# Degrees from the sum of a count table's three tiles: eight products of ones in place of 24

**Profiler page.** How to read it: one execution, slowest core, us unless ns; L and a number is a source line. 1 busy time by engine, 2 the same in 40 slices (tenths; PEclk the granted TensorE clock), 3 DMA queues, 4 the chain that set the end, 5 groups by cost and what they waited for, 6 DMA issues and landing times.

```text
span 755.0 us, 10566 instructions
## 1 busy us (share of the span) xinstructions
PE 741.2 (98%) x3740; PEld 645.2 (85%) x3740; DVE 382.6 (51%) x810; ACT 296.8 (39%) x469; POOL 397.4 (53%) x265
## 2 busy tenths in 40 slices
PE   8999999999999999999999999999999999999994
PEld 6999999998777788888888888888888888888883
DVE  6699995446379938642242423241332423232975
ACT  5573333334469833643233233232232332324312
POOL 2046887874677833364454444544544544445941
PEclk9999999999999999999999999999999999999998
DMA  8974444546210345843233233232232232224302
GB/s 320 416 310 124 138 137 144 136 116 202 57 1 1 87 138 158 343 141 113 89 107 111 85 109 110 84 111 107 87 111 95 100 111 89 106 83 168 112 28 84
DMA packets 36055, 97.58 MB, mean 129 GB/s; under 512 B 12150, under 2 KB 13943, under 8 KB 35510
## 3 DMA queue, kind: packets, MB, share of 16 engines
q1 hardware_dynamic: 26064, 92.42, 34.0%
q0 software_dynamic: 9616, 4.61, 4.4%
q10 hardware_dynamic: 342, 0.13, 0.1%
HBM read 89.59 MB, written 7.55 MB: 129 GB/s over the span
## 4 chain that ended last, share of the span: by engine, by line
PE 97%; DMA 1%; DVE 1%; issue 0%; SPq 0%; ACT 0%; POOLq 0%; POOL 0%; DVEq 0%
PE bank L1246 27%; PE bank L1248 27%; PE bank L1247 27%; PE bank L1502 5%; PE bank L1499 4%; PE bank L1330 2%; PE bank L1344 2%; PE bank L1268 2%; DMA raw<-weights 1%; PE bank L1463 1%; PE bank L1562 0%; PE bank L1436 0%; SPq L417 0%; ACT w_hi L631 0%; DVE logit_b L1037 0%
## 5 line engine op out<-in xcount | busy, mean ns | idle before, releaser
L500 POOL TENSOR_TENSOR w_lo<-raw,w_hi 128x1024 fp32r<-128x1024 f32 x84 | 208.8, 2488 | 213.7 <-ACT w_hi L646 181.9
L646 ACT ACTIVATE w_hi<-raw 128x1024 fp32r<-128x1024 f32 x100 | 105.8, 1058 | 202.9 <-PE bank L1248 197.1
L1248 PE MATMUL bank<-w_hi,mean_lo 128*128 128x512 f32 x378 | 148.3, 392 | 0.0
L1247 PE MATMUL bank<-w_lo,mean_hi 128*128 128x512 f32 x378 | 148.2, 392 | 0.0
L1246 PE MATMUL bank<-w_hi,mean_hi 128*128 128x512 f32 x378 | 147.0, 389 | 0.0
L1186 DVE TENSOR_TENSOR bank<-bank,rcount 128x384 f32<-128x384 f32 x64 | 36.3, 566 | 199.0 <-PE bank L1502 198.7
L550 POOL DMA_INDIRECT count_table<-found,place_at x51 | 86.1, 1688 | 46.9 <-DMA count_table<-found,place_at 39.3
L1248 PEld LDWEIGHTS bank<-w_hi,mean_lo 128*128 128x128 f32 x378 | 70.9, 188 | 14.9
L1247 PEld LDWEIGHTS bank<-w_lo,mean_hi 128*128 128x128 f32 x378 | 70.9, 188 | 13.7
L1246 PEld LDWEIGHTS bank<-w_hi,mean_hi 128*128 128x128 f32 x378 | 71.0, 188 | 13.4
L899 DVE TENSOR_TENSOR w_lo<-raw,w_hi 128x1024 fp32r<-128x1024 f32 x51 | 62.4, 1224 | 16.1 <-ACT w_hi L646 7.8
(11 more groups left out here) (217 smaller groups left out, 1403.8 us busy)
## 6 DMA issues: line engine op xcount, KB each, us to landing
raw<-weights SPq DMA_DIRECT2D x137, 512.0 KB, 3.2
count_table<-nothing SPq DMA_DIRECT2D x8, 576.0 KB, 14.2
a_hi<-count_table SPq DMA_DIRECT2D x1, 4608.0 KB, 14.4
ahead<-weights SPq DMA_DIRECT2D x4, 512.0 KB, 15.2
keys_b<-key_row POOLq DMA_DIRECT2D x1, 1728.0 KB, 15.7
raw<-weights SPq DMA_DIRECT2D x6, 256.0 KB, 8.3
keys_a<-key_row POOLq DMA_DIRECT2D x1, 1536.0 KB, 11.1
x<-x_nat SPq DMA_DIRECT2D x1, 1536.0 KB, 7.3
```

The costliest lines, as they stand in the source:

```text
L500: g.tensor_tensor(w_lo[:, s], raw[:, s], w_hi[:, s], ALU.subtract).then_inc(lo_split, 1)
L646: a.activation(w_hi[:, s], raw[:, s], ACT.Copy).then_inc(hi_split, 1)
L1247: mm(dst, l_hi, r_lo, start=False, stop=False)
L1248: return mm(dst, l_lo, r_hi, start=False, stop=stop)
```

**Timings so far.**

| | before |
|---|---|
| time, median of 3 runs | 758.54 us (757.8 to 759.69) |
| profiled execution: its time / its span | 756.71 us / 755.0 us |
| TensorE busy (matmul) | 741.2 us, 98% of the span |
| VectorE busy | 382.6 us, 51% |
| ScalarE busy | 296.8 us, 39% |
| GpSimd busy | 397.4 us, 53% |
| chain of waits, share on TensorE | 97% |
| mean granted TensorE clock | 0.995 |

**Computes.**

```python
def _L1_gnn_ref(x, edge_index, edge_type, weight, root, bias, w_gate, b_gate):
    ...                                            # _rgcn:
        msgs = x[src]
        out = x @ root + bias
        for r in range(weight.shape[0]):           # 8 relations
            mask = (edge_type == r).astype(x.dtype)
            sums = jax.ops.segment_sum(msgs * mask[:, None], dst, num_segments=n)
            cnt = jax.ops.segment_sum(mask, dst, num_segments=n)
            mean = sums / jnp.maximum(cnt, 1.0)[:, None]
            out = out + mean @ weight[r]
    u = _rgcn(x, edge_index, edge_type, weight, root, bias)
    z = jnp.concatenate([u, x], axis=1) @ w_gate + b_gate
    return jnp.tanh(u) * z + x * (1.0 - z)
x = _layernorm(x + attention(x, ...))              # x1, 384 x 1024
x = _layernorm(x + _L1_gnn_ref(x, edge_index, edge_type_8, ...))
```

**Modification.** VectorE adds the three source tiles of `a_hi` into a new tile `a_sum`, in halves of four relations and in four additions of 128 x 1536 elements. TensorE makes each degree with one product of ones with `a_sum`, and waits for a half before the first and the fifth of them. VectorE's order changes too: the additions stand around `take_x1t_lo(2)` and the weight unit's low part, and the second and third `take_x1h_lo` go behind the instruction that makes `counted`.

```diff
+        a_sum = sb("a_sum", R * N, F32R, z1)
...
+            tiles = a_hi[:, :].bitcast(F32).rearrange("p (r t n) -> p r t n", r=R, t=NT)
+            sums_of = a_sum[:, :].rearrange("p (r n) -> p r n", r=R)
+            def add_first(h):
+                r = slice(h * R // 2, (h + 1) * R // 2)
+                return d.tensor_tensor(sums_of[:, r, :], tiles[:, r, 0, :], tiles[:, r, 1, :], ALU.add)
+            def add_last(h):
+                r = slice(h * R // 2, (h + 1) * R // 2)
+                d.tensor_tensor(sums_of[:, r, :], sums_of[:, r, :], tiles[:, r, 2, :], ALU.add).then_inc(a_summed, 1)
+            def most_of(n, r0, r1):
+                v.wait_ge(cnt_taken, r1)
+                return d.tensor_reduce(most[:, n:n + 1], rcount[:, r0 * N:r1 * N], AX.X, ALU.max)
+            v.wait_ge(a_loaded, 16)
+            after(add_first(0))
             take_x1t_lo(2)
+            add_last(0)
+            after(add_first(1))
+            next_lo(U_ROOT + RING)
+            add_last(1)
+            after(most_of(0, 0, 4))
             take_x1h_lo(0)
-            take_x1h_lo(1)
-            next_lo(U_ROOT + RING)
-            take_x1h_lo(2)
-
-            for n, (r0, r1) in enumerate(((0, 4), (4, 6), (6, R))):
-                v.wait_ge(cnt_taken, r1)
-                after(d.tensor_reduce(most[:, n:n + 1], rcount[:, r0 * N:r1 * N], AX.X, ALU.max))
+            after(most_of(1, 4, 6))
+            after(most_of(2, 6, R))
             after(d.tensor_tensor(most[:, 0:1], most[:, 0:1], most[:, 1:2], ALU.max))
             after(d.tensor_tensor(most[:, 0:1], most[:, 0:1], most[:, 2:3], ALU.max))
             d.tensor_scalar(counted[:, :], most[:, 0:1], EXACT, None, ALU.is_lt).then_inc(counted_made, 1)
+            take_x1h_lo(1)
+            take_x1h_lo(2)
...
                 if n == 0:
                     pe.wait_ge(ones_made, 1)
-                    pe.wait_ge(a_loaded, 16)
+                if n in (0, R // 2):
+                    pe.wait_ge(a_summed, 1 + n // (R // 2))
...
-                for t in range(NT):
-                    m = slice((r * NT + t) * N, (r * NT + t + 1) * N)
-                    last = mm(dst, ones_r[:, :], a_hi[:, m], start=t == 0, stop=t == NT - 1 and not with_lo)
-                if with_lo:
+                if not with_lo:
+                    last = mm(dst, ones_r[:, :], a_sum[:, r * N:(r + 1) * N], start=True, stop=True)
+                else:
+                    for t in range(NT):
+                        m = slice((r * NT + t) * N, (r * NT + t + 1) * N)
+                        mm(dst, ones_r[:, :], a_hi[:, m], start=t == 0, stop=False)
```

More of the change, by code:

```diff
@@ L299, in build @@
         a_ready = sem("a_ready")
+        a_summed = sem("a_summed")
         cnt_summed = sem("cnt_summed")
```

**After the run.** New time over old: 0.9948, so faster.

The changed kernel took 754.8 us (median of 6 runs, 754.18 to 757.29), the kernel before 759.19 us in the same comparison (6 runs, 757.8 to 759.79). The ratio is 0.9948, with a 95% interval of 0.9931 to 0.9964: 2.7 to 5.2 us less. "Faster by over 0.3%", which is what was measured, had been given 0.42, and "within 0.3%" 0.52.

What follows compares the result with a forecast made beforehand. The prediction took TensorE, without a gap where the change acts, as the bound: 2.8 us off the chain less 0.8 us of waits leaves 2.0 us gained, giving 756.5 us, between 755.2 and 758.0.

Steps and rivals of the forecast that it cites:

- Faster by over 0.3%: Whole kernel: the case that the change shortens the time by over 0.3%; chance 0.42.
- within 0.3%: Whole kernel: the case that the time stays within 0.3% of before; chance 0.52.
- Sixteen products off the chain, 2.8 us: TensorE's degrees: eight products in place of 24, at 0.175 us a product, take 2.8 us off the chain.
- 0.8 us given back in waits: TensorE's degrees: about 0.7 us waiting at the fifth degree, perhaps 0.1 us on ScalarE emptying two count banks.
- The decision on VectorE comes two or three us later: VectorE: decision and inverted degrees come two or three us later, with root units 4 to 7 to hide behind.
- The way to the other side, additions of 3 us each: VectorE's adds take 3 us, not 1.85, beside weight loading; TensorE waits some 5 us, time about 760.8 us.

**Why the prediction was right in direction and half in size.**

The main cause of the gain is 3.0 us in one stage, from the first degree product to the end of the first edge sums: 22.89 us before, 19.89 us after. 1.83 us of it are TensorE's shorter degrees; 1.1 us are a gap of TensorE at the branch into the relations, gone because the decision came later and the branch sooner, so that a load of weights which follows the decision no longer ran ahead of the fetch of the branch's code. The stage repeats: 22.89, 22.82 and 22.79 us in three kernels with the old degrees, the old order and no load held back, 19.89, 19.89 and 19.99 us in three with the change.

- **Sixteen products off the chain, 2.8 us: right.** A pair of degrees adds 0.34 us where it took 1.04 to 1.06, which is 2.8 us for four pairs.
- **0.8 us given back in waits: right in kind, a little small.** The forecast was 0.7 us for the fifth degree's sum and 0.1 us for the two count banks that ScalarE empties, 2.0 us to stay. Measured were 0.7 us (0.6 from start to start, and 0.1 that the pair behind the wait took longer) and 0.3 us, and 1.83 us stayed. Each addition took 1.75 us where 1.85 was reckoned. With eight products of one tile and no additions the degrees took 6.07 us against 6.54, so the waits for the sums cost 0.5 us more than the banks alone would have.
- **The decision on VectorE comes two or three us later, hides behind the root units and was put at nothing: this step failed.** It came 1.0 us later in the stage and did hide, but it moves other work. ScalarE rounds the first relation's weights only after the decision: at 331.72 us before the change, at 336.11 us after it. GpSimd's low part, the freeing of the ring slot and the next 512 KB load follow. Before the change that load ran from 336.4 to 338.4 us, just behind the branch at 335.73, and the page of code at the branch's target was fetched only as it ended, 2.6 us after the branch. After the change the load began at 341.0 us, 3.5 us behind the branch, and the page came 0.95 us after the branch: the gap was gone. About two thirds of this shift is the branch itself, which the shorter degrees bring 1.83 us forward in the stage, and one third the later decision. With that load held back alone, and the old degrees and VectorE's old order, the gap vanished and the stage fell from 22.79 to 21.78 us. With the additions but 24 products, so a late decision alone, it fell from 22.89 to 21.79. With eight products of one tile and VectorE's old order, so an early branch alone, the gap went too. Moving the branch's target in the program did nothing: 22.82 us, with the gap.
- **What the stage does not explain.** The medians differed by 4.4 us, the stage by 3.0. The other 1.4 us are left to the stages ahead, where executions of one kernel differ by several microseconds (TensorE reached the first degree between 318.6 and 323.6 us in the nine profiles, and what follows the stage took 413.06 us both before and after). No run shows that the change moves them. The kernel before took 759.19 us in six runs, but 757.08 us in 31 and 758.0 us in 25 later ones, so part of the 4.4 us is chance in those six. A kernel with the very instructions of the changed one, and only its untaken path longer, had 757.35 us in ten runs, no gain against 757.08; with six scatters of edges left out of both, the medians differed by 2.24 us and the stages by 2.80. The range of 755.2 to 758.0 us was too narrow for that spread as well, and that the time fell below it, where the stage alone would give 759.19 - 3.0 = 756.2 us, is the luck of the runs as far as is known.
- **The way to the other side, additions of 3 us each, did not come about:** 1.75 us for each.

**What to carry to other kernels.**

When the engine that sets the end is fed without gaps, a change of a few products is worth their issue time less the new waits, and that sum held here to 0.2 us. But look also at what a decision releases when it moves against the branch that it steers: on another engine it may hold the next rounding, with it a buffer and a load, and the load may meet the fetch of code at that branch. Where the spread between executions is as large as the effect, compare the same stage in two traces, and prove the cause with an experiment that changes one wait.

**What the runs showed of the hardware.**

**A taken branch fetches code, and a load in progress can delay it.** Before the change TensorE's sequencer took the branch some 4 us before the products ahead of it were done, and still the gap was 1.09 us, because the 16 KB page of code (0.93 us by itself) started only 2.64 us behind the branch, as a 512 KB load ended. The Trainium skill, in Runtime: NRT & Kernel Launch, section Instruction fetch mechanics, states that a taken branch whose target isn't in the window forces a DMA fetch before execution goes on. The trace agrees: in all nine kernels a 16 KB fetch starts 0.95 to 2.64 us behind the branch, and the first product behind the branch starts 2.4 us after it or later. That the fetch can wait for a load is what the runs add: holding the load back took 1.01 us off the stage.

**An addition of 128 x 1 took 2.32 us.** One of the small steps to the decision takes 0.16 us when GpSimd is idle. In the changed kernel it took 332.56 to 334.88 us, and GpSimd's run of three low parts ended at 325.74 + 9.12 = 334.86 (GpSimd's timeline, changed kernel):

```profile
325.74 9.12 POOL L502 TENSOR_TENSOR w_lo<-raw,w_hi 128x1024 fp32r<-128x1024 f32 x3 [9.88 <-ACT w_hi L617]
```

The same three took 7.21 us before. In the kernel before with eight products of one tile in place of 24 the small addition took 2.18 us and ended at 332.19, GpSimd's run at 332.17:

```profile
324.59 7.58 POOL L500 TENSOR_TENSOR w_lo<-raw,w_hi 128x1024 fp32r<-128x1024 f32 x3 [9.99 <-ACT w_hi L615]
...
330.01 2.18 DVE L1161 TENSOR_TENSOR most<-most 128x1 f32<-128x1 f32 x1
```

That held the decision back there: it came only 0.35 us sooner in the stage, though the branch came 2.3 us sooner, and the gap went with VectorE's order unchanged. Whether the gap would have stayed without this hold, no run shows. The Trainium skill, in SBUF — State Buffer, section SBUF: two separate sides, states that the port pair which VectorE and GpSimd share is locked for a whole instruction when VectorE reads two operands from SBUF against a GpSimd operation that reads SBUF. The trace agrees: a tiny instruction ends with GpSimd's.
